# Row maxima of an attention layer: the first 48 row products taken two key blocks at a time

**Trace summary.** One profiled execution on the slowest core, in us unless ns is written; L12 is line 12 of the kernel. 1 busy time (PEld: TensorE's weight loads), 2 busy tenths in 40 slices (PEclk: granted clock), 3 DMA queues, 4 the chain that ended last, 5 costly groups with the idle time before them and its releaser, 6 DMA issues.

```text
span 354.2 us, 5179 instructions; the slowest of 8 cores (345.1 to 354.2 us)
## 1 busy us (share of the span) xinstructions
PE 327.8 (93%) x1919; PEld 160.7 (45%) x1919; DVE 237.3 (67%) x430; ACT 218.5 (62%) x438; POOL 47.8 (14%) x80
## 2 busy tenths in 40 slices
PE   5999999999799898997997999999979999999994
PEld 3345542222133232321321323354557888888884
DVE  4875589899599898995995999991155711211225
ACT  1687204256588787995885989888755633324253
POOL 9638002102111112111111110000000000000000
PEclk9899999599899999998998999999999999999998
DMA  7665835596667666658567553000000000000001
GB/s 184 217 206 141 237 112 189 152 240 193 192 174 226 175 190 173 192 139 218 154 197 216 163 156 143 0 2 1 2 4 2 0 0 2 0 0 0 2 1 59
DMA packets 22689, 41.21 MB, mean 116 GB/s; under 512 B 7574, under 2 KB 13934, under 8 KB 22662
## 3 DMA queue, kind: packets, MB, share of 16 engines
q0 software_dynamic: 7008, 23.74, 23.2%
q1 hardware_dynamic: 15654, 17.11, 17.1%
HBM read 24.32 MB, written 4.95 MB: 83 GB/s over the span
## 4 chain that ended last, share of the span: by engine, by line
PE 72%; DVE 11%; DMA 9%; ACT 3%; SPq 3%; issue 2%; ACTq 0%
PE ps_row L1011 21%; PE ps_sum L897 14%; DVE part_max L670 8%; PE ps_col L874 8%; DMA Q<-max_part 7%; PE ps_row L845 6%; PE ps_col L801 5%; PE ps_col L827 4%; PE ps_row L874 4%; SPq L399 3%; PE ps_col L885 2%; PE ps_row L914 2%; DMA x_in<-in_x_keys 2%; PE ps_col L1011 2%; ACT probs L565 2%
## 5 line engine op out<-in xcount | busy, mean ns | idle before, releaser
L670 DVE TENSOR_REDUCE part_max<-ps_row 128x1 f32<-128x512 f32 x256 | 159.7, 684 | 27.3 <-PE ps_row L845 25.5
L565 ACT ACTIVATE probs<-ps_col 128x512 f32<-128x512 f32 x202 | 106.1, 602 | 45.1 <-PE ps_col L874 41.2
L845 PE MATMUL ps_row<-K,Q 54*128 54x512 bf16 x256 | 90.4, 411 | 3.8 <-DVE part_max L670 2.8
L874 PE MATMUL ps_col<-Q,K 54*128 54x512 bf16 x324 | 78.8, 397 | 9.3 <-DMA Q<-max_part 9.3
L897 PE MATMUL ps_sum<-probs,V 128*17 128x512 f32 x512 | 70.4, 623 | 0.7 <-ACT probs L565 0.7
L874 PEld LDWEIGHTS ps_col<-Q,K 54*128 54x128 bf16 x324 | 26.8, 97 | 78.5 <-ACT probs L565 39.7
L1011 PE MATMUL ps_row<-hid,weights 128*128 128x512 f32 x256 | 59.9, 398 | 0.0
L1011 PEld LDWEIGHTS ps_row<-hid,weights 128*128 128x128 f32 x256 | 48.5, 190 | 11.2
L760 DVE TENSOR_TENSOR hid<-raw,hid 128x512 fp32r<-128x512 f32 x24 | 16.6, 690 | 48.5 <-ACT hid L624 48.4
L874 PE MATMUL ps_row<-Q,K 54*128 54x512 bf16 x108 | 43.5, 403 | 0.8 <-ACT probs L565 0.8
L623 ACT ACTIVATE raw<-ps_row,scale 128x512 f32<-128x512 f32 x16 | 11.0, 687 | 37.9 <-PE ps_row L1011 37.9
(11 more groups left out here) (98 smaller groups left out, 292.5 us busy)
## 6 DMA issues: line engine op xcount, KB each, us to landing
weights<-w_stage POOLq DMA_DIRECT2D x22, 512.0 KB, 5.7
w_stage<-in_ffn_h POOLq DMA_DIRECT2D x16, 512.0 KB, 5.0
K<-k_rows SPq DMA_DIRECT2D x16, 216.0 KB
k_rows<-stage SPq DMA_DIRECT2D x8, 384.0 KB, 5.6
w_stage<-in_ffn_w POOLq DMA_DIRECT2D x6, 512.0 KB, 5.0
K<-k_rows SPq DMA_DIRECT2D x16, 144.0 KB
x_in<-in_x_keys SPq DMA_DIRECT2D x4, 512.0 KB, 8.6
K<-k_rows SPq DMA_DIRECT2D x16, 72.0 KB
```

The lines of the kernel that those rows point to most:

```text
L565: nc.scalar.activation(probs[g % 2][:, e, :], col_bank[COL_BANK[4 * g + e]][:, :], ACT.Exp).then_inc(exp_done, 1)
L670: nc.vector.reduce_max(part_max[:, p, side, tile, c:c + 1], ps_row[:, n % RRING * BANK:(n % RRING + 1) * BANK], AX_X).then_inc(row_free, 1)
L845: nc.tensor.matmul(ps_row[:, n % RRING * BANK:(n % RRING + 1) * BANK], Q[p % SLOTS][side][rows, tile:NQ:QT], K[p % SLOTS][side][rows, c * ...
L874: nc.tensor.matmul(col_bank[COL_BANK[k]][:, :], K[p % SLOTS][side][rows, tt * P:(tt + 1) * P], Q[p % SLOTS][side][rows, :], start=(half == ...
```

**Starting point.**

| | before |
|---|---|
| time, median of 3 | 354.16 us (352.94 to 355.04) |
| profiled execution | 356.07 us |
| its span (slowest core; the others 345.1 to 352.2) | 354.2 us |
| TensorE busy | 327.8 us, 93% |
| VectorE busy | 237.3 us, 67% |
| ScalarE busy | 218.5 us, 62% |
| row maxima, line 670 | 256 instructions, 159.7 us, mean 684 ns |
| exponentials, line 565 | 256 instructions, 139.5 us |

**Task.**

```python
q, k, v = split_heads(x @ Wq), split_heads(x @ Wk), split_heads(x @ Wv)
qc = q - q.mean(axis=-1, keepdims=True)
kc = k - k.mean(axis=-1, keepdims=True)
cov = jnp.einsum('bhsd,bhtd->bhst', qc, kc) / D
var_comp = q_var[..., :, None] * k_var[..., None, :] / D
attn = jax.nn.softmax(cov + var_comp, axis=-1)
out = jnp.einsum('bhst,bhtd->bhsd', attn, v)   # heads merged, then @ Wo
x = layernorm(x + out @ Wo)
h = silu(tlin(x, w1)) * tlin(x, w2)            # tlin: x @ w.T, scaled by column
h = gelu(tlin(h, h1)); h = gelu(tlin(h, h2))
x = layernorm(x + tlin(h, w3))
```

**Patch.** The first 48 row products become 24 units of two neighbouring key blocks a and b of the same queries. TensorE makes a - b in one PSUM bank (q times a, plus minus q times b, accumulated) and b in another. ScalarE writes the positive part of a - b to SBUF. One VectorE instruction adds b, which gives max(a, b), and takes the maximum along the row. GpSimd makes minus q for two pairs and clears the entries of part_max that the second block would have filled.

The order of the opening stage changes with it: all 48 rows stand ahead of the quads, mixed with halves of V pieces as START has it; quads carry four rows each from the first on; the matmuls that kept TensorE busy between rows (FILL) go. The last high part (item 12) is made on ScalarE ahead of the copies of V pieces 2 and 3 instead of behind the latter.

```diff
-FIRST_ROWS = (16, 12)
-EXTRA_ROWS = {0: (1, 2), 1: (1, 2), 2: (1, 1), 3: (1, 1), 4: (0, 1), 5: (0, 1)}
+START = [(0,), (0,), "V", (0,), (0,), "V", (0, 1), "V", (0, 1), "V", (0, 1), "V", (0, 1), "V", (0, 1), "V", (0, 1), "V", (0, 1), (0, 1),
+         (1,), (1,), (1,), (1,)]
+UNIT_SIDES = [side for step in START if step != "V" for side in step]
+UNITS = len(UNIT_SIDES)
+D_RING, B_RING = 2, 3
...
-    _lanes = lanes_of(_g, [min(2 + _extra[side], _left[side]) for side in range(2)])
+    _lanes = lanes_of(_g, [min(2, _left[side]) for side in range(2)])
...
-        for _side, _item in enumerate(_pair):
-            if _item and _item[0] == "row":
+        _step = [(_item, _side) for _side, _item in enumerate(_pair) if _item]
+        for _item, _side in sorted(_step, key=lambda x: ("heavy", "row", "light").index(x[0][0])):
+            if _item[0] == "row":
...
-ROWS_AHEAD = (4, 4, 4, 4)
-FILL = 2
+PIECE_BANK = [i % CRING if i < len(PIECES) - NV + V_FIRST else i % 2 for i in range(len(PIECES))]
...
+                    nc.gpsimd.tensor_scalar(qneg[p][side][rows, :], Q[p][side][rows, :], -1.0, 1.0, ALU.mult, ALU.mult).then_inc(neg_made, 1)
...
-            for v in range(1, NV):
-                copy_v(v)
-                if v == 3:
-                    high(LAST_ITEM)
-                if v == 4:
-                    mid(LAST_ITEM)
+            def above_zero(u):
+
+                act.wait_ge(d_ready, u + 1)
+                if u >= D_RING:
+                    act.wait_ge(unit_free, u - D_RING + 1)
+                nc.scalar.activation(above[u % D_RING][:, :], d_bank[u % D_RING], ACT.Relu).then_inc(above_made, 1)
+
+            copy_v(1)
+            high(LAST_ITEM)
+            copy_v(2)
+            mid(LAST_ITEM)
+            copy_v(3)
...
+            def reduce_unit(u):
+
+                p, side, tile, c = ROW_ORDER[2 * u]
+                dve.wait_ge(b_ready, u + 1)
+                dve.wait_ge(above_made, u + 1)
+                nc.vector.tensor_tensor_reduce(above[u % D_RING][:, :], b_bank[u % B_RING][:, :], above[u % D_RING][:, :], 1.0, LOWEST, ALU.add,
+                                               ALU.max, part_max[:, p, side, tile, c:c + 1]).then_inc(unit_free, 1)
...
+            behind_high(LAST_ITEM)
+            low(LAST_ITEM)
...
+                if what == "first":
+                    operands_landed(2 * u)
+                    if u >= D_RING:
+                        pe.wait_ge(above_made, u - D_RING + 1)
+                    nc.tensor.matmul(d_bank[u % D_RING], own, keys[0], start=True, stop=False)
+                elif what == "minus":
+                    pe.wait_ge(neg_made, 2 * p + side + 1)
+                    nc.tensor.matmul(d_bank[u % D_RING], minus, keys[1], start=False, stop=True).then_inc(d_ready, 1)
+                else:
+                    if u >= B_RING:
+                        pe.wait_ge(unit_free, u - B_RING + 1)
+                    elif u == B_RING - 1:
+                        pe.wait_ge(v_copied, 2)
+                    nc.tensor.matmul(b_bank[u % B_RING][:, :], own, keys[1], start=True, stop=True).then_inc(b_ready, 1)
...
+                elif n == SINGLE:
+                    pe.wait_ge(above_made, UNITS)
+                    pe.wait_ge(unit_free, UNITS)
...
-            for n in rows:
-                keep_warm(FILL, ring[3])
-                row_product(n)
+            u, half = 0, 2 * V_FIRST
+            for step in START:
+                if step == "V":
+                    values(half // 2, (half % 2,))
+                    half += 1
+                else:
+                    for what in ("first", "minus", "last"):
+                        for i in range(len(step)):
+                            unit_product(u + i, what)
+                    u += len(step)
```

More of the change, by code:

```diff
@@ L48 @@
 LOW_HALF = 0xFFFF
+LOWEST = -3.0e38
 HEAVY = 3
@@ L108 @@
 _made = [0, 0]
-for _side in range(2):
-    for _ in range(FIRST_ROWS[_side]):
+for _side in UNIT_SIDES:
+    for _ in range(2):
         ROW_ORDER.append(row_of(_side, _made[_side]))
@@ L116 @@
         break
-    _extra = EXTRA_ROWS.get(_g, (0, 0))
-    _lanes = lanes_of(_g, [min(2 + _extra[side], _left[side]) for side in range(2)])
+    _lanes = lanes_of(_g, [min(2, _left[side]) for side in range(2)])
     LANES.append([])
     for _pair in zip(*_lanes):
-        for _side, _item in enumerate(_pair):
-            if _item and _item[0] == "row":
+        _step = [(_item, _side) for _side, _item in enumerate(_pair) if _item]
+        for _item, _side in sorted(_step, key=lambda x: ("heavy", "row", "light").index(x[0][0])):
+            if _item[0] == "row":
                 LANES[-1].append(("row", len(ROW_ORDER)))
@@ L125 @@
                 _made[_side] += 1
-            elif _item:
+            else:
                 LANES[-1].append(_item)
 ROWS_ALL = len(ROW_ORDER)
+SINGLE = 2 * UNITS
 TAIL = len(LANES)
@@ L171 @@
 PIECES = [("F", f) for f in range(FIRST_F)] + [("V", 0)] + [("F", FIRST_F + c) for c in range(KC)] + [("V", v) for v in range(1, NV)]
-LAST_ITEM_AT = 16
 V_FIRST = 4
-ROWS_AHEAD = (4, 4, 4, 4)
-FILL = 2
+PIECE_BANK = [i % CRING if i < len(PIECES) - NV + V_FIRST else i % 2 for i in range(len(PIECES))]
+PIECE_BEFORE = [max([j for j in range(i) if PIECE_BANK[j] == PIECE_BANK[i]], default=-1) for i in range(len(PIECES))]
 ITEMS = [("F", 0), ("F", 1), ("F", 2), ("var", "Q"), ("F", 3), ("F", 4), ("F", 5), ("var", 0),
@@ L241, in build_layer @@
         stage_at = place_at[0]
+        spare_at = stage_at - size(shapes[-1], F32R)
         w_stage = [sb(f"w_stage{i}", [P, CHECK], F32) for i in range(W_STAGE)]
@@ L283, in build_layer @@
         x1T = sb("x1T", [P, 2, EC, BANK], F32R)
+        qneg = [[at(f"qneg{p}{side}", [P, NQ], BF16, spare_at + (2 * p + side) * NQ * 2) for side in range(2)] for p in range(2)]
+        above = [at(f"above{i}", [P, BANK], F32, spare_at + 4 * NQ * 2 + i * BANK * 4) for i in range(D_RING)]
+        assert 4 * NQ * 2 + D_RING * BANK * 4 <= size(shapes[-1], F32R)
         x1 = at("x1", [P, QT, E], F32, hid1_at + 2 * FC * BANK * 4)
@@ L301, in build_layer @@
         col_bank = ps_col + [ps_row[:, RRING * BANK:(RRING + 1) * BANK]]
+        d_bank = [ps_row[:, i * BANK:(i + 1) * BANK] for i in range(D_RING)]
+        b_bank = [ps_row[:, 2 * BANK:3 * BANK], ps_row[:, 3 * BANK:4 * BANK], ps_col[2]]
         var_q = ps_row[:, 3 * BANK:4 * BANK]
@@ L328, in build_layer @@
         row_ready, row_free = sem("row_ready"), sem("row_free")
+        neg_made, max_cleared, d_ready, above_made, b_ready, unit_free = (
+            sem("neg_made"), sem("max_cleared"), sem("d_ready"), sem("above_made"), sem("b_ready"), sem("unit_free"))
         max_step, max_ready = sem("max_step"), sem("max_ready")
@@ L463, in move @@
                 pool.wait_ge(w_staged[i], (m // W_STAGE + 1) * DMA)
+                if n == len(shapes) - 1:
+                    pool.wait_ge(unit_free, UNITS)
                 pool.dma_start(weights[n][:, :, :].rearrange("p c o -> p (c o)")[:, lo:lo + CHECK].bitcast(F32),
@@ L474, in _ @@
             nc.gpsimd.memset(eps[:, :], EPS).then_inc(eps_set, 1)
+            nc.gpsimd.memset(part_max[:, 0:2, :, :, :], LOWEST).then_inc(max_cleared, 1)
             pool.wait_ge(fixed_stored, FIXED_STORES * DMA)
@@ L478, in _ @@
                 load_rows(pool, p, True)
+            for p in range(2):
+                for side in range(2):
+                    if p == 0 and side == 0:
+                        pool.wait_ge(q_heavy_landed, HEAVY_LOADS * DMA)
+                    elif side == 1 or p:
+                        pool.wait_ge(first_landed[p], (SIDE_LOADS - (0 if p else HEAVY_LOADS)) * DMA)
+                    if p or side:
+                        pool.wait_ge(neg_made, 2 * p + side)
+                    else:
+                        pool.wait_ge(max_cleared, 1)
+                    rows = slice(HEAVY_AT[side], HEAVY_AT[side] + HEAVY_ROWS)
+                    nc.gpsimd.tensor_scalar(qneg[p][side][rows, :], Q[p][side][rows, :], -1.0, 1.0, ALU.mult, ALU.mult).then_inc(neg_made, 1)
             pool.wait_ge(max_landed[0], MAX_PARTS * DMA)
@@ L490, in bank_free @@
         def bank_free(eng, i):
-            if i < CRING:
+            if PIECE_BEFORE[i] < 0:
                 return
-            kind, n = PIECES[i - CRING]
+            kind, n = PIECES[PIECE_BEFORE[i]]
             if kind == "F":
@@ L510, in high @@
                 if kind == "F":
-                    src = ps_col[PIECES.index(ITEMS[s]) % CRING]
+                    src = ps_col[PIECE_BANK[PIECES.index(ITEMS[s])]]
                     act.wait_ge(f_in_psum, which + 1)
@@ L532, in copy_v @@
                 nc.scalar.activation(V[:, 2 * v:2 * v + 2, :, 0:D],
-                                     ps_col[PIECES.index(("V", v)) % CRING][:, :].rearrange("p (j h d) -> p j h d", j=2, h=H),
+                                     ps_col[PIECE_BANK[PIECES.index(("V", v))]][:, :].rearrange("p (j h d) -> p j h d", j=2, h=H),
```

(69 more changed lines are left out.)

**Effect.** Run time went up by 7.1%.

| | before | after |
|---|---|---|
| time, median of all four runs | 354.6 us (352.94 to 364.44) | 380.02 us (377.05 to 382.82) |
| median of three, the longest run left out | 354.16 us | 379.65 us (377.05 to 380.39) |
| ratio | | 1.071 (1.061 to 1.080) |
| span of the slowest core | 354.2 us | 377.9 us (the others 367.8 to 374.1) |
| granted TensorE clock, by core | 0.964 to 0.986 | 0.913 to 0.940 |

The change costs 7%. In some runs the cores of one die show a lower granted clock and the time is some per cent longer, so the times of the experiments are medians without such runs, and one value where a single run is left. The kernel before took 353.6 to 354.0 us beside the first five experiments.

What follows compares the result with a forecast made beforehand. VectorE's row reductions were taken to bound the kernel at first. The opening stage was to gain 4.5 us, with new load waits cancelling the vanished waits for maxima: -4.5 us in sum, 349.5 us, range 343 to 357.

Steps and rivals of the forecast that it cites:

- VectorE bounds the rows at first, and units halve that: First 48 rows: TensorE waits for VectorE's reductions; 24 two-source instructions take 16 us instead of 29.
- The 61 us at which the stage could end: Opening stage: TensorE's own sum of 23.7 us for products and V pieces would let it end near 61 us.
- ScalarE meets item 12, the last high part, too early, and the opening stage ends at 67 us: Opening stage: first positive part starts at about 45 us, TensorE stalls some 6 us, stage ends at about 67 us.
- The 4.5 us of gain: After the opening stage, eight column groups at 2.53 us bring the ninth to about 88 us, against 92.5 before.
- The waits for maxima go: TensorE's waits for maxima, 9.3 us in 5, should go since rows are eight further ahead.
- New waits for loads of 2 to 3 us cancel what the old ones give: Five pairs from pair 3: opening row needs loads two groups earlier; waits of 2 to 3 us each cancel the gain.
- The way to the other side: Stall at 38 to 45 us drops clock, V products run half rate, load waits exceed old by 1 us a pair: 358 us; slower 0.21.

Runs made afterwards that it cites:

- the first five experiments: Changed kernel: quads 4, 5 without rows 351.35 us, plus later item 12 344.0, quad 4 alone 357.5, small products behind wait 395.6; old kernel with rows ahead 373.4.
- the one with half the lead: Changed kernel with no rows in quad 4 alone, so four rows further ahead than the kernel before instead of eight: 357.5 us, ratio 1.012.

**Why the prediction was wrong.**

Forecast were 349.5 us, 343 to 357, with 0.62 for faster. Measured were 380.0 us, 7.1% slower. The main cause of the outcome is the eight rows of lead that the units leave behind: the first row product of pairs 3 to 7 comes two quads sooner (a quad is a group of four column products, 2.5 us), while its loads cannot start before the columns of an earlier pair have freed the slot. TensorE waits 5.0 us for each, 25.0 us in all, with the remaining columns of the quad behind the row in its queue, and runs at half clock behind the waits. With the same units but two quads emptied of rows, which takes the lead away, the kernel took 351.35 us; the old kernel without any unit but with that lead took 373.4 us, against 354.0.

**VectorE bounds the rows at first, and units halve that: borne out, but not seen by itself.** The new instruction takes 0.69 us by itself and 0.61 us in a run, with an accumulator read of 0.08 us that overlaps the next. The Trainium skill, VectorE: DVE Perf Modes, section "Two Vector instructions with no wait between them", says that an operation that also writes its accumulator is two instructions; the trace agrees. VectorE's sum over the kernel fell from 237.3 to 226.3 us. The 61 us at which the stage could end were not reached even without the stall at its start: with ScalarE's late item behind the eighth unit the last unit was reduced at 64.5 us.

**ScalarE meets item 12, the last high part, too early, and the opening stage ends at 67 us: the mechanism right, the size too small.** ScalarE waited for a store until 42.16 us, the first positive part came at 44.5 us and TensorE sat idle for 5.8 us, all as forecast. Missing from the sum was the clock: 0.50 from 44 to 50 us and 0.78 to 56 us, while the forecast took V products at full rate in its likeliest case. The last unit was reduced at 71.3 us, 4.3 later than forecast, and the clock was at 0.50 again from 68 to 74 us. So the ninth quad began at 94.3 us and not at 88 us.

The 4.5 us of gain were the difference between a ninth quad at 88 us and one at 92.5 us. That reading was wrong: at 92.5 us a wait of 2.1 us for maxima ends inside the ninth quad of the kernel before, the quad itself begins at 89.6 us, and this wait is one of the five in the 9.3 us that were counted apart. So the gain forecast from the opening stage was 1.6 us, and it became a loss of 4.7 us: the loads of pair 3 were issued at 94.82 instead of 90.14 us. With item 12 moved behind the eighth unit, beside the emptied quads, they were issued at 86.9 us and the time was 344.0 us.

**The waits for maxima go: right.** None is left, where there were 9.3 us in 5.

**New waits for loads of 2 to 3 us cancel what the old ones give: this is the step that failed.** The wait was named, with the right place and the right five pairs, and mis-sized. The issue of the last load ends 8.7 us after the slot is free, and four groups of columns take 10.1 us, so a wait of 2 to 3 us leaves 3.4 to 4.4 us from the end of that issue to the last landing. It was 6.0 us for pair 3 and up to 8.2 us. It had been 6.35 us for pair 3 in the kernel before too, where the twelve loads had landed 15.0 us after the slot was free: against 10.1 us that is a wait of 4.9 us. The five waits measured 5.0 us on average.

Then the clock was left out: the 6 us behind a wait ran at 0.51. With small products in place of the wait, so that the clock stays at 1.00, the kernel took 370.3 us instead of 379.65, with a period of 25.7 us a pair instead of 28.2. About 2 us are lost behind a wait, two fifths as much again as the wait itself. The Trainium skill, TensorE: Matmul & The Clock Gate, section "HAM oscillation — how this bites in real kernels", describes a loop in which each wait for a DMA drops the clock and every next piece starts at half rate; by that rule each of the five waits costs more than its length, and the trace agrees, with a clock of 0.50 or 0.51 over the 4.4 us behind each.

The old waits were taken to be worth as much as the new ones. They weren't: four periods of a pair took 23.8 us each before the change and 28.2 us after it, which is 17.5 us of the 23.7 by which the slowest core's span grew. The opening stage, with 1.6 us of gain forecast and 4.7 us lost, missed by 6.3 us.

**The way to the other side** was put at 358 us, with a drop of the clock in the opening stage and 1 us more of waits a pair. It was this very mechanism, with the excess at 4.4 us a pair.

What stays open is why the last loads take so long, and why up to 9.0 us from their issue after the change against 7.1 us before it. Weights move on another queue at the same time, and the DMA engines were 0.60 busy in the wait, but no run took the weights away.

**What to carry to other kernels.**

Work that is pulled forward moves every consumer behind it. Ahead of a change that leaves a schedule further ahead, list what each later step needs (a freed slot, a landed load) and how much slack there was; here two quads, 5 us, were more than the slack of 0.2 to 2.4 us. With that lead taken away the kernel took 351.35 us, with half of it 357.5 us and with all of it 380 us, so half the lead costs about a fifth of the whole. An in-order engine that waits for a step that nobody needs yet holds up the steps that are needed. A wait has to be priced with the clock behind it, and a group of loads by the landing of its last one, in the trace of the kernel as it is.

**What had not been expected of the hardware.**

- The price of a wait isn't proportional to its length. On one core, with 11.0 us of waits in sum, the clock was 0.99 and 0.96 from 160 us on; with 20.6 us in sum, on the same core of the kernel after, it was 0.83 and 0.91.
- The same length can cost or not. Three cores of the kernel after and three of the one with half the lead have waits for loads of 0.4 to 6.4 us. Over the 4.4 us behind a wait, the clock was 0.50 to 0.63 for all fourteen of 3.4 us and more. Below that it varied: a wait of 2.32 us was followed by 1.00, one of 2.27 us by 0.50 and one of 2.80 us by 1.00.
- The last load of a pair is 54 rows. Such a load took 2.5 us from issue to landing at best, but at the end of a train of twelve all had landed only 5.6 to 9.0 us after its issue.
- 42 small products of 0.11 us ahead of each of five waits, where TensorE would have been idle, made the kernel 9.4 us faster though they compute nothing.
